# Moving the work beside a selective scan to other positions, and eight row buffers with one weight load held back in an expert stage

**Trace summary.** One profiled execution on the slowest core, in us unless ns is written; L12 is line 12 of the kernel. 1 busy time (PEld: TensorE's weight loads), 2 busy tenths in 40 slices (PEclk: granted clock), 3 DMA queues, 4 the chain that ended last, 5 costly groups with the idle time before them and its releaser, 6 DMA issues. The chain is left out here.

```text
span 1802.5 us, 25577 instructions
## 1 busy us (share of the span) xinstructions
PE 1544.0 (86%) x8253; PEld 1205.1 (67%) x8253; DVE 1190.3 (66%) x2174; ACT 860.2 (48%) x1428; POOL 781.2 (43%) x638
## 2 busy tenths in 40 slices
PE   5899999997787697688777898777999977999997
PEld 3677777775466575576666753256777647888886
DVE  4798888986698998998999550044545333444443
ACT  4555555541489769779876132112312221333332
POOL 7566676765255755765776120000001142234432
PEclk9999999999988899898999999889999988999998
DMA  5434434341100000000000629902950018775222
GB/s 183 179 130 154 156 145 186 114 151 50 38 1 1 1 1 1 1 1 1 1 1 2 246 94 397 421 22 43 289 153 16 30 61 312 254 234 144 45 39 27
DMA packets 60167, 194.92 MB, mean 108 GB/s; under 512 B 9568, under 2 KB 37600, under 8 KB 43008
## 3 DMA queue, kind: packets, MB, share of 16 engines
q1 hardware_dynamic: 50256, 176.83, 26.5%
q0 software_dynamic: 9792, 16.60, 4.4%
HBM read 128.22 MB, written 65.18 MB: 107 GB/s over the span
## 5 line engine op out<-in xcount | busy, mean ns | idle before, releaser
L1043 DVE TENSOR_TENSOR_SCAN s_hs<-s_dA,bank 128x512 f32<-128x512 f32 x256 | 301.9, 1206 | 14.9 <-PE bank L733 6.5
L722 PE MATMUL bank<-ident,s_w 128*128 128x128 f32 x1024 | 172.0, 295 | 48.1 <-DVE s_hs L1043 34.1
L733 PE MATMUL bank<-ident,s_hs 128*128 128x128 f32 x1024 | 170.5, 294 | 47.1 <-DVE s_hs L1043 28.0
L1173 POOL TENSOR_TENSOR s_w<-s_dtxT,s_bc 128x512 f32<-128x512 f32 x128 | 133.0, 1040 | 151.5 <-PE bank L722 148.0
L733 PEld LDWEIGHTS bank<-ident,s_hs 128*128 128x128 f32 x1024 | 129.4, 151 | 80.2 <-DVE s_hs L1043 45.1
L39 PE MATMUL bank<-xT,w_in_high 128*128 128x512 f32 x512 | 171.2, 405 | 12.4 <-DVE xT L369 7.0
L881 ACT ACTIVATE s_dA<-s_dt,s_neg_a 128x512 f32<-128x512 f32 x256 | 172.9, 712 | 9.4 <-DVE s_hs L1043 9.3
L722 PEld LDWEIGHTS bank<-ident,s_w 128*128 128x128 f32 x1024 | 127.4, 152 | 70.7 <-DVE s_hs L1043 41.2
L39 PE MATMUL bank<-s_w,s_xT 128*128 x702 | 167.7, 383 | 2.6 <-DVE s_hh L2514 1.5
L1182 POOL TENSOR_TENSOR s_y<-s_y,s_part 128x512 f32<-128x512 f32 x118 | 151.9, 1288 | 29.8 <-ACT s_part L893 29.4
L413 DVE SCALAR_TENSOR_TENSOR acc<-bank,taps,acc 128x511 f32<-128x511 f32 (+2 forms) x192 | 142.9, 747 | 25.8 <-ACT acc L320 21.2
(11 more groups left out here) (378 smaller groups left out, 3206.1 us busy)
## 6 DMA issues: line engine op xcount, KB each, us to landing
s_w<-expert_parts SPq DMA_DIRECT2D x16, 2176.0 KB, 11.7
s_W<-in_s_W SPq DMA_DIRECT2D x32, 1024.0 KB, 17.2
expert_rows<-s_pad SPq DMA_DIRECT2D x8, 2193.0 KB, 22.4
expert_low<-in_s_w SPq DMA_DIRECT2D x16, 1088.0 KB, 5.0
expert_parts<-expert_high SPq DMA_DIRECT2D x16, 1088.0 KB, 4.2
expert_parts<-expert_low SPq DMA_DIRECT2D x16, 1088.0 KB, 4.0
s_Wg<-in_s_Wg SPq DMA_DIRECT2D x16, 1024.0 KB, 18.7
w_in<-in_W_inT SPq DMA_DIRECT2D x4, 1024.0 KB, 7.0
```

The costliest lines, as they stand in the source:

```text
L722: mm = pe.transpose(input_bank(g, c)[:, t * P:(t + 1) * P], w[:, g % 2, t, c * P:(c + 1) * P], ident[:, :])
L733: mm = pe.transpose(state_bank(g, t)[:, c * P:(c + 1) * P], hs[:, g % 2, c, t * P:(t + 1) * P], ident[:, :])
L1043: dve.tensor_tensor_scan(hs[:, g % 2, c, :], dA[:, (g * MI + c) % AHEAD, :], input_bank(g, c)[:, :], 0.0, ALU.mult, ALU.add).then_inc(hs_r ...
L1173: pool.tensor_tensor(w[:, g % 2, t, :], dtxT[:, b % 2, t, :], bc[:, b % 2, t, g % S:g % S + 1].broadcast_to([P, INNER]), ALU.mult).then_in ...
```

**Starting point.**

| | before |
|---|---|
| time, median of 3 runs | 1811.96 us |
| profiled execution: its time, its span | 1804.35 us, 1802.5 us |
| mean granted TensorE clock | 0.947 of full |
| TensorE matmul busy | 1544.0 us (86%) |
| VectorE busy | 1190.3 us (66%) |
| ScalarE busy | 860.2 us (48%) |
| GpSimd busy | 781.2 us (43%) |
| VectorE busy, 660 to 980 us (inside the scan stage) | 297.3 of 320 us |
| TensorE busy, same stretch | 251.4 of 320 us |
| one VectorE scan, 128x512 | 1.21 us, 256 of them |

**Reference program.**

```python
# scan stage, on x = layernorm(h); result is added to h
xz = x @ in_proj_w
xi, z = jnp.split(xz, 2, axis=-1)
xc = silu(causal_depthwise_conv(xi, conv_w, taps=4) + conv_b)
dt_raw, Bs, Cs = (bcdt[..., :1], bcdt[..., 1:1 + S], bcdt[..., 1 + S:])   # bcdt = xc @ x_proj_w
dt = jax.nn.softplus(dt_raw * dt_w + dt_b)
dA = jnp.exp(dt[..., None] * A[None, None])
dBx = dt[..., None] * Bs[:, :, None, :] * xc[..., None]
def step(h, inp):
    dA_t, dBx_t, C_t = inp
    h = jnp.clip(dA_t * h + dBx_t, -10000.0, 10000.0)
    return (h, jnp.einsum('bds,bs->bd', h, C_t))
y = (ys + xc * D) * jax.nn.silu(z)
return y @ out_proj_w

# expert stage, added to h
w, idx = jax.lax.top_k(softmax(xt @ Wg.T), 2)
w = w / (w.sum(axis=-1, keepdims=True) + 1e-20)
h = silu(einsum('td,ehd->teh', xt, W1)) * einsum('td,ehd->teh', xt, W3)
y = einsum('te,ted->td', cw, einsum('teh,edh->ted', h, W2))   # cw holds w at idx
```

**Patch.** In the scan stage the projections of x come every four positions in place of every five, those of z at 14, 19, 25 and 28; ScalarE reads a bank of a projection two positions after it was issued in place of one; the silus and their two activation table loads come once per batch (at position 31) in place of twice (23 and 33); the softplus is issued as copies (36 to 39), exponentials (40 to 43) and logarithms (43 to 46), where the copies and exponentials shared 38 to 41 and the four logarithms stood together at 42; the step sizes come one per position; several small products move by one to three positions. In the expert stage there are eight row buffers in place of five, and the load of expert 1's weights, in place of expert 2's, is the first to wait for the gather of the second slot.

```diff
--- before.py
+++ after.py
@@ -597,6 +597,7 @@
     S, LIM, SURE = 16, 10000.0, 9000.0
     G = B * S
     AHEAD = 6
+    Z_AT = (14, 19, 25, 28)
     with ExitStack() as ctx:
         sem = lambda n: K["sem"]("s2_" + n)
         sb = lambda n, s, d=F32: ctx.enter_context(nc.sbuf_tensor("s2_" + n, s, d))
@@ -770,19 +771,19 @@
                     return
                 if q == 10:
                     turn_norm(n)
-                if q in (12, 17, 22, 27):
-                    project_x(n, (q - 12) // 5)
-                if q in (14, 19, 24, 29):
-                    project_z(n, (q - 14) // 5)
-                if q == 36:
+                if q in (12, 16, 20, 24):
+                    project_x(n, (q - 12) // 4)
+                if q in Z_AT:
+                    project_z(n, Z_AT.index(q))
+                if q == 33:
                     raw_dt(n, (0, 1))
-                if q == 37:
+                if q == 34:
                     raw_dt(n, (2, 3))
-                if q == 38:
+                if q == 35:
                     state_factors(n)
-                if 50 <= q < 54:
-                    turn_dtx(n, q - 50)
-                if q == 55:
+                if 51 <= q < 55:
+                    turn_dtx(n, q - 51)
+                if q == 56:
                     turn_bounds(n)
 
             keep_busy(14, 5)
@@ -905,28 +906,24 @@
                     return
                 if q == 11:
                     nm.act_copy(act, n)
-                if q in (13, 18, 23, 28):
-                    tap(n, (q - 13) // 5)
-                if q in (15, 20, 25, 30):
-                    take_z(n, (q - 15) // 5)
-                if q == 23:
-                    silu_x(n, (0, 1))
+                if q in (14, 18, 22, 26):
+                    tap(n, (q - 14) // 4)
+                if q - 2 in Z_AT:
+                    take_z(n, Z_AT.index(q - 2))
+                if q == 31:
+                    silu_x(n, range(MI))
                     if n == 1:
                         silu_z(0, range(MI))
-                    silu_z(n, (0, 1))
+                    silu_z(n, range(MI))
                     act.preload_act_table_set("natural_log_exp_and_others")
-                if q == 33:
-                    silu_x(n, (2, 3))
-                    silu_z(n, (2, 3))
-                    act.preload_act_table_set("natural_log_exp_and_others")
-                if 38 <= q < 42:
-                    softplus_in(n, q - 38)
-                    softplus_exp(n, q - 38)
-                if q == 42:
-                    for m in range(MI):
-                        softplus_ln(n, m)
-                if 51 <= q < 55:
-                    take_dtx(n, q - 51)
+                if 36 <= q < 40:
+                    softplus_in(n, q - 36)
+                if 40 <= q < 44:
+                    softplus_exp(n, q - 40)
+                if 43 <= q < 47:
+                    softplus_ln(n, q - 43)
+                if 53 <= q < 57:
+                    take_dtx(n, q - 53)
 
             nm.act_copy(act, 0)
             act.wait_ge(loaded, 80)
@@ -1084,20 +1081,19 @@
                     nm.dve_stats(dve, n)
                 if q == 2:
                     nm.dve_apply(dve, n)
-                if 15 <= q < 35 and (q - 15) % 5 < 3:
-                    convolve(n, (q - 15) // 5, (q - 15) % 5 + 1)
-                if q == 38:
+                if 15 <= q < 31 and (q - 15) % 4 < 3:
+                    convolve(n, (q - 15) // 4, (q - 15) % 4 + 1)
+                if q == 36:
                     largest_x(n)
                 if q == 43:
                     take_factors(n)
                 if q == 44:
                     largest_factor(n)
-                if q in (46, 47):
-                    step_size(n, 2 * (q - 46))
-                    step_size(n, 2 * (q - 46) + 1)
-                if q == 50:
+                if 46 <= q < 50:
+                    step_size(n, q - 46)
+                if q == 52:
                     largest_step(n)
-                if q == 57:
+                if q == 59:
                     surely_small(n)
 
             def all_states(b, clipped):
@@ -1200,8 +1196,8 @@
                     return
                 if q == 1:
                     nm.pool_rstd(pool, n)
-                if 46 <= q < 50:
-                    weigh_x(n, q - 46)
+                if 47 <= q < 51:
+                    weigh_x(n, q - 47)
 
             nm.pool_rstd(pool, 0)
             for m in range(MI):
@@ -2294,7 +2290,7 @@
     E, F, TOK = 8, 704, B * T
     NTT = TOK // P
     NT = (2 * TOK + E * P - 2) // P
-    XR, YR = 5, 3
+    XR, YR = 8, 3
     XW = D + 2
     FC = [(i * P, min(P, F - i * P)) for i in range(-(-F // P))]
     with ExitStack() as ctx:
@@ -2337,7 +2333,7 @@
                     if e == RING:
                         sp.wait_ge(table_ready, 3)
                     sp.wait_ge(y_psum, sp.value_load(endi[0:1, e - RING:e - RING + 1], min_val=1, max_val=NT))
-                if e == 2:
+                if e == 1:
                     sp.wait_ge(x_gathered[1], 16)
                 need(sp, w_loaded, 32 * e)
                 for i in range(2):
```

**Estimate beforehand.** VectorE was taken to bound the scan loop. From 1812 us, 7 us in the loop and 5 us in the expert stage came off, giving 1800; expected 1800.5 us, between 1791 and 1811 us.

**Outcome.** The kernel now needs 1.0% more time.

The changed kernel takes 1828.69 us (median of 18 runs, 1820.16 to 1835.60) against 1809.43 us before (18 runs): ratio 1.010, 95% interval 1.0083 to 1.0117, so 15 to 21 us slower. The profiled execution has a span of 1820.6 us, 18.1 us more than before.

What follows compares the result with a forecast made beforehand.

Steps and rivals of the forecast that it cites:

- 7 us won in the scan loop: Scan loop: ScalarE's saved time and the spread softplus together give back somewhat under half of 16.3 us, 7 us.
- 5 us in the expert stage: Expert stage: about 4 us from holding expert 1's weight load, plus extra row buffers at a 1.2 us wait; together about 5.
- What bounds the loop: Scan loop: VectorE sets the pace, busy 297 of the 320 us from 660 to 980 us, its work unchanged.
- 16.3 us: Scan loop: VectorE's idle time that could be won, 7.4 and 3.1 us for state transposes, 5.8 us for decays.
- it reads them one position after their issue; two positions should take most of that away: Scan loop: ScalarE's 14.9 us of waiting for TensorE's projections would mostly go if it read them two positions after issue.
- Waits for output products stay: Scan loop: VectorE's waits for TensorE's output products would not change; no gain or loss counted.
- the strongest way to a slower end: Scan loop: the single silu visit holds ScalarE some 7 us, costing VectorE 3 to 4 us more per batch: 1822 us.
- the decays made ahead: Scan loop: the single silu visit could outlast ScalarE's decays made ahead, also stopping sums of y and state transposes.
- ScalarE's 22 us: Scan loop: most of 14.9 us waiting for projections plus 7.7 us of table loads saved on ScalarE, not on the path.
- what is left of the scatter, 3.81 us: Expert stage: the last scatter of routed rows falls from 7.88 us to 3.81 us without a weight load beside it.

**Why the prediction was wrong.**

The forecast was 1800.5 us, 7 us won in the scan loop and 5 us in the expert stage; measured were 1828.69 us. The loop lost 27.3 us by the trace, and the expert part alone, put into the kernel before, won 8 us.

**What bounds the loop: right.** VectorE sets its pace, and its busy time in the loop hardly changed (448.2 us before, 443.7 after). The error was to count only how much of its idle time could go, 16.3 us, and not how much could come: from the first scan of the loop to position 60 of batch 3 VectorE's idle time went from 33.5 to 65.3 us.

**The step that failed: "it reads them one position after their issue; two positions should take most of that away".** ScalarE's wait for projections was taken as a matter of when ScalarE comes. The first half of the same edit, projections every four positions in place of five, was put at nothing: it was not laid against the other user of the bank. From the second batch on all four tiles of x go through one PSUM bank (a bank of the memory that TensorE writes its products to). The convolution of a tile ends at VectorE's positions 17, 21 and 25; the next projection stood at TensorE's positions 16, 20 and 24. TensorE carries out its program in order, so it stood there (12.1 us from 530 us on, against next to none before), with the state transposes and output products behind it. The place costs even where the wait is short: at position 16 the projection waited 0.17 us only, but its own 1.98 us now came ahead of the output product of position 17, where it had come behind. VectorE then waited 3.55 and 4.02 us for the two output products of a batch, to add them to the residual, where it had waited 1.40 and 1.07 us. So the step "Waits for output products stay" failed with it: in all they went from 8.8 to 19.0 us. ScalarE's own wait grew, from 14.9 to 17.2 us. With the three projections put at 17, 21 and 25 and nothing else changed, the kernel took 1811.3 us against 1828.7 us. That is the main cause: this move alone takes back 17.4 of the 19 us of the slowdown, and 16.5 of the 27.3 us that the loop lost (10.8 us were left). How much of it is the wait for the bank and how much the order was not measured.

**The single visit: foreseen as the strongest way to a slower end, but too small and for another reason.** The change gathers ScalarE's silus of a batch, with their two table loads, at position 31. Put at 3 to 4 us per batch, it stands in a stretch (positions 28 to 40) that lost 7 to 9 us in each. The forecast looked at the decays made ahead. These held in the changed kernel: VectorE's waits for them went from 5.8 to 0.5 us. What did not hold was a tile that ScalarE weighs at the visit's own position, behind it, and that TensorE needs two positions later: TensorE waited 4.66 us for it in each of two batches and 6.7 us in the first, then ran the step-size product, which the change had moved from positions 36 and 37 to 33 and 34, before the state transposes. What moving it costs by itself was not measured. With the projections moved and that tile put ahead of the visit TensorE no longer waited for it, VectorE's waits for states fell from 23.8 to 3.6 us, and the loop was 12.1 us shorter (1804.9 against 1811.3 us; the ratios to the kernel before, 0.9987 and 1.0006, are not apart beyond their intervals). So the wait is shown, and its price in the time only roughly. In the first batch, whose visit holds twelve silus, that cure did little: VectorE then waited 3.8 us for a decay, as the forecast had feared. Two shorter visits, on top of the moved projections, gave 1811.0 us, as much as without: each has such a tile behind it. On the changed kernel as it stands two visits gave 1818.7 us, 10 us of the 19. The two causes overlap, so their single gains (17.4 and 10 us) do not add.

**ScalarE's 22 us: counted as part of a gain, and no gain of VectorE's time is seen to come of them.** The 14.9 us of waiting stayed. 7.7 us of table loads did go. The Trainium skill, "ScalarE: Activation LUTs", section "What ACT_TABLE_LOAD costs", gives 1283 ns for a load; the trace agrees, 1.28 us each. But ScalarE was not on the path, as the forecast itself said, and the work gathered in one place held up the engines that wait for it: with the visit split in two and its loads back, the changed kernel was 10 us faster.

**The softplus: a gain, as forecast, but with no term of its own.** The 7 us of the forecast were for the spread and ScalarE's time together. Spread alone, at positions one to two later than in the change and with everything else as before, it makes the loop 6.8 us shorter and the kernel 1803.5 us against 1806.5 us (ratio 0.9967, 0.9941 to 0.9994). That nearly equals the 7 us, which is luck: the forecast did not say that the spread would give them.

**The expert stage: right, 5 us forecast, 4 to 12 us measured** (1801.0 us with this part alone, 8 us faster at the middle). The load held back takes the last scatter of rows from 7.88 to 2.49 us and the first product 4 to 5 us nearer. It is capped there, since 160 filler matmuls of TensorE (17.97 us, products that nothing reads) end last afterwards. The forecast took what is left of the scatter, 3.81 us, from a scatter of another kind; it is 2.49 us. The next expert's weights did arrive in time. The row buffers are worth some 0.7 us by the step of one slot, 7.39 and 7.43 us with five of them, 6.70 to 6.84 us in five traces of six with eight. The two parts were not timed apart. What makes the other 3 us of the middle value is open; one stall of 6 to 7 us, which comes in some executions of this stage and not in others, is larger.

**Do the parts explain the whole?** The loop's change in the trace less the 8 us of the expert stage, beside the measured change by the ratio, all in us against the kernel before:

| kernel | loop, trace | less 8 us | measured |
|---|---|---|---|
| the change | +27.3 | +19 | +18 |
| with the silus in two visits | +15.2 | +7 | +9 |
| with the projections moved | +10.8 | +3 | +1 |
| with both | +6.0 | -2 | +3 |
| projections moved, tile ahead of the visit | -1.3 | -9 | -2 |

All but the last agree to 5 us. The last is 7 us off, and its interval is 4 us to either side: the trace of one execution promises more than the times bear out, and that stays open.

**What to carry to other kernels.**

When work is laid at fixed positions beside a loop, list for each piece both ends: what it waits for on the other engines (the bank's last reader too, not only the input), and what stands behind it in program order with how many positions to spare; a piece one position ahead of its bank's release stops all that follows, and a piece put ahead of a product that another engine waits for delays it by its own length. Gathering work to save table loads makes one long stay of an engine, so what others need soon goes ahead of it. Time won on an engine that is off the path is not a term of the sum until a wait of the engine on the path is named that it ends.

**What the runs showed of the hardware that was not expected.**

A wait on TensorE cost more than its length. After 2.41 us of waiting for the convolution the projection itself took 3.41 us, where after 1.80 us it took 1.99:

```profile
674.45 1.99 PE L667 MATMUL bank<-s2n_xT,s_w_in 128*128 128x512 f32 x4 [1.80 <-DVE s_acc L975]
...
687.26 3.41 PE L667 MATMUL bank<-s2n_xT,s_w_in 128*128 128x512 f32 x4 [2.41 <-DVE s_acc L975]
```

The granted clock was 1.00 of full from 674.5 to 676.3 us and 0.56 from 687.3 to 690.6 us, so the slow projection ran mostly at the lower of the clock's two levels, 1.2 GHz in place of 2.4. The same followed the 4.66 us of waiting at 703.5 us: a clock of 0.50, and 3.12 us for a product that next took 1.88 us. The Trainium skill, "TensorE: Matmul & The Clock Gate", section "HAM oscillation — how this bites in real kernels", describes waits for a DMA, repeated at each tile, that drop the clock and make the next tile's work start slow; the rows agree with that, here for waits on other engines.

Over the whole loop the clock fell little, from 0.92 to 0.91 of full, so it is not the main part of the 27 us. Before and after (busy us of PE, PEld, DVE, ACT, POOL, then the granted clock, DMA share and GB/s):

```profile
497.64:979.32 481.68, 379.54 (x2447) 306.10 (x2446) 448.16 (x515) 397.07 (x634) 306.66 (x272) 0.92 0.00 1
...
496.88:1005.85 508.97, 389.59 (x2447) 307.49 (x2446) 443.69 (x514) 388.64 (x628) 308.13 (x271) 0.91 0.00 1
```

In the expert stage one stall makes most of the difference between traces. The same code took 258.4 us from the first to the last slot's products in the trace of the kernel before and 265.3 us in that of the kernel with the softplus alone, and 6.8 of these 6.9 us lie in one slot, which took 13.48 us where the others take 6.70. Four of the eight traces have one such slot, of 12.9 to 13.5 us. In three of them TensorE waits 4.5 to 4.6 us for VectorE, which stands behind a scatter of results that takes 10.2 us, where others take 3.8 us. With the expert part alone:

```profile
1604.16 10.24 DMA out_h<-s_yt,s_xt
...
1616.22 0.79 PE L2402 MATMUL bank<-s_w,s_hT 128*128 x1 [4.60 <-DVE s_hT L2530]
```

An expert's weights were being loaded during that scatter (1602 to 1617 us). In the fourth trace the wait, 4.76 us, is for a gather. Other slow scatters, such as one of 9.16 us at 1539.79 us in the kernel before, stopped nothing, and what makes the stall come in one execution and not in another is open. Such a stall is the size of several of the effects above; the loop's length read from a trace was the steadier measure, 481.4 and 481.7 us in the two traces with the same code in the loop.
